# Query rotation summed in PSUM, odd heads' sine product on VectorE, all key rotations in the query stage

**Trace summary.** One profiled execution on the slowest core, in us unless ns is written; L12 is line 12 of the kernel. 1 busy time (PEld: TensorE's weight loads), 2 busy tenths in 40 slices (PEclk: granted clock), 3 DMA queues, 4 the chain that ended last, 5 costly groups with the idle time before them and its releaser, 6 DMA issues. The chain is left out here.

```text
span 490.0 us, 7906 instructions; the slowest of 8 cores (487.1 to 490.0 us)
## 1 busy us (share of the span) xinstructions
PE 418.0 (85%) x2709; PEld 313.6 (64%) x2709; DVE 328.1 (67%) x637; ACT 219.8 (45%) x596; POOL 200.6 (41%) x186
## 2 busy tenths in 40 slices
PE   0794888973797899899799999999999997778996
PEld 0562334531364566666587898999999886556885
DVE  4206999998199868676236877777777778653342
ACT  1142344432364447465145455655644554425432
POOL 2159656589399500200015546444554443211000
PEclk9996999998659599999999999999999999999999
DMA  7930226000155000000040005003000300000001
GB/s 181 177 72 0 75 57 190 1 1 0 49 174 195 1 1 1 0 3 1 0 194 1 1 2 194 2 1 143 15 1 1 115 1 1 2 0 1 1 1 43
DMA packets 14074, 23.27 MB, mean 47 GB/s; under 512 B 5673, under 2 KB 12526, under 8 KB 13268
## 3 DMA queue, kind: packets, MB, share of 16 engines
q1 hardware_dynamic: 12516, 21.46, 15.0%
q0 software_dynamic: 832, 1.06, 1.1%
q10 hardware_dynamic: 688, 0.26, 0.2%
HBM read 22.24 MB, written 0.52 MB: 46 GB/s over the span
## 5 line engine op out<-in xcount | busy, mean ns | idle before, releaser
L357 DVE TENSOR_TENSOR q_straight<-q_straight,q_crossed 96x512 f32<-96x512 f32 x32 | 57.3, 1828 | 15.5 <-POOL q_crossed L243 14.9
L243 POOL TENSOR_TENSOR q_crossed<-q_crossed,sin_q 96x1024 f32<-96x1024 f32 x16 | 39.8, 2488 | 22.3 <-ACT q_crossed L197 22.3
L815 POOL TENSOR_TENSOR group_low<-staging,group_high 128x512 fp32r<-128x512 f32 (+1 forms) x18 | 33.2, 1859 | 37.4 <-ACT group_high L1083 37.4
L283 PE MATMUL q_big_ps<-q_q_full,staging 128*96 128x512 f32 x64 | 32.7, 635 | 7.8 <-DVE q_straight L363 6.7
L500 PE MATMUL a_weight_ps<-ident,a_weights 128*86 128x128 f32 x192 | 30.9, 304 | 5.8 <-DVE a_weights_t L621 5.8
L556 ACT ACTIVATE a_weights<-a_score_ps,a_peak 128x257 f32<-128x257 f32 x64 | 29.6, 469 | 10.0 <-DVE a_peak L616 9.8
L197 ACT ACTIVATE q_crossed<-q_big_ps 96x1024 f32<-96x1024 f32 x16 | 16.3, 1020 | 39.2 <-DVE q_straight L357 35.3
L633 DVE TENSOR_SCALAR a_weights<-a_weights,a_inverse 128x257 f32<-128x257 f32 x64 | 32.3, 547 | 1.1
L309 PE MATMUL q_query_ps<-q_straight,q_gmap 96*64 96x512 f32 x64 | 17.4, 667 | 15.9 <-DVE q_straight L357 15.9
L69 PE MATMUL s_vg_ps<-group_low,rows_high 128*128 128x512 f32 x64 | 28.0, 438 | 1.9 <-ACT s_values L1049 1.8
L500 PEld LDWEIGHTS a_weight_ps<-ident,a_weights 128*86 128x86 f32 x192 | 21.6, 134 | 12.3 <-issue 10.5
(11 more groups left out here) (255 smaller groups left out, 1224.8 us busy)
## 6 DMA issues: line engine op xcount, KB each, us to landing
staging<-in_slot_w SPq DMA_DIRECT2D x4, 2304.0 KB, 10.9
staging<-in_wq SPq DMA_DIRECT2D x4, 512.0 KB, 12.7
fold_w<-in_xwo_t SPq DMA_DIRECT2D x1, 2048.0 KB, 13.1
staging<-in_ffn_a SPq DMA_DIRECT2D x1, 1856.0 KB, 8.2
staging<-in_wkq SPq DMA_DIRECT2D x4, 384.0 KB, 7.4
staging<-in_ffn_b SPq DMA_DIRECT2D x1, 1344.0 KB, 6.8
staging<-in_ctx POOLq DMA_DIRECT2D x2, 510.0 KB, 12.0
fold_w<-in_wqr_t SPq DMA_DIRECT2D x1, 768.0 KB, 12.1
```

Of the source, the lines that this page charges most:

```text
L243: pool.tensor_tensor(crossed[h % 2][:, :, :, :], crossed[h % 2][:, :, :, :], over_batches(rotation["sin_q"][:, :, :]), ALU.mult).then_inc( ...
L283: last = pe.matmul(big_ps[h % 2][0:QC, c, :], wkq_raw[k % 2][:, j, c * QC:(c + 1) * QC], q_full[h % 2][:, :], start=True, stop=True)
L357: last = dve.tensor_tensor(straight[h % 4][:, c, :, :], straight[h % 4][:, c, :, :], crossed[h % 2][:, 1 - c, :, :], ALU.add)
L815: pool.tensor_tensor(low, part_of(staging[m % 2], part), high.bitcast(F32), ALU.subtract).then_inc(low_ready[part], 1)
```

**Old kernel.**

| | before |
|---|---|
| median of 3 runs | 493.62 us |
| profiled execution | 491.85 us, span 490.0 us (cores 487.1 to 490.0) |
| busy: TensorE, VectorE, ScalarE, GpSimd | 418.0, 328.1, 219.8, 200.6 us |
| mean granted TensorE clock (slowest core) | 0.948 |
| query stage | from 0 to about 130 us |

**Reference program.**

```python
q_hk = (hidden_q @ Wq.T).reshape(B, S, H, K)          # B, S, D = 128, 32, 256; H, K = 16, 128
q_big = einsum('bshk,hkq->bshq', q_hk, w_kc_q)        # q: 192
q_big = q_big * cos_q + rotate_half(q_big) * sin_q    # rotate_half: the halves swapped, one negated
kv_r = kv_c * cos_k + rotate_half(kv_c) * sin_k       # kv_c: (128, 257, 64)
q_r = einsum('bshq,hqr->bhsr', q_big, W_qr)
k_r = einsum('bld,hdr->bhlr', kv_r, W_kr)
attn = softmax(einsum('bhsr,bhlr->bhsl', q_r, k_r))
ctx_c = einsum('bhsl,bld->bhsd', attn, kv_r)
ctx_lat = einsum('bhsd,hkd->bhsk', ctx_c, w_kc_kv)
out = ctx_lat.reshape(B, S, H * K) @ Wo.T
```

**Patch.** The product with the cosine is written back into q_big's PSUM buffer, and the sum reads it there. For odd heads (`own`) VectorE multiplies q_big by the sine straight from PSUM; even heads keep the copy by ScalarE and the product by GpSimd. A PSUM buffer is released by the sum (`turned_ready`). All eight groups of keys are rotated in the query stage, one in each even step; `keys` holds one copy instead of two, and the turn of the keys in `attend` becomes two matmuls with the identity where it was one transpose. The loads of weights and context are laid out in whole rows per partition and go out on one queue in a new order; the weights of a head are split five steps ahead instead of seven; a second fold of weights needs half as many waits.

```diff
+        own = range(1, H, 2)
+        keys_at = {t: t // 2 for t in range(0, H, 2)}
...
-            return t + 7 if HG <= t + 7 < H else None
+            return t + 5 if HG <= t + 5 < H else None
...
+            load_wq(0)
+            load_wkq(0)
+            load_wq(1)
+            sp.dma_start(fold_w[:, 0:NP * (CQ + CD)], w["fold"]).then_inc(s["g_loaded"], 16)
+            for k in range(2):
+                half = slice(k * B // 2, (k + 1) * B // 2)
+                sp.dma_start(raw[:, half, :, :].rearrange("p b c d -> p b (c d)"), w["ctx"][:, half, :]).then_inc(raw_loaded[k], 16)
+            load_wkq(1)
...
-            early = [n for n in range(B // 2 // KB) if n not in keys_at.values()]
-            for n in early:
-                rotate_keys(pool, s, raw, turning, rotation, keys, n * KB, n)
...
-                if at(2) is not None:
-                    h = at(2)
-                    pool.wait_ge(s["big_ready"], h + 1)
+                if at(1) is not None and at(1) not in own:
+                    h = at(1)
+                    pool.wait_ge(s["big_ready"], shared(h))
                     pool.tensor_tensor(crossed[h % 2][:, :, :, :], crossed[h % 2][:, :, :, :], over_batches(rotation["sin_q"][:, :, :]),
                                        ALU.mult).then_inc(s["crossed_ready"], 1)
...
                 if t in keys_at:
+                    pool.wait_ge(raw_loaded[keys_at[t] * KB * 2 // B], 16)
                     rotate_keys(pool, s, raw, turning, rotation, keys, keys_at[t] * KB, keys_at[t])
...
-                    until(pe, s["big_ready"], h - 1)
-                    until(pe, s["straight_ready"], h - 1)
+                    until(pe, s["turned_ready"], h - 1)
...
+                    big = big_ps[h % 2][0:QC, :, :].rearrange("p c (b s) -> p c b s", s=S)
+                    if h in own:
+                        dve.wait_ge(s["big_done"], h + 1)
+                        dve.tensor_tensor(crossed[h % 2][:, :, :, :], big, over_batches(rotation["sin_q"][:, :, :]), ALU.mult).then_inc(s["own_crossed"], 1)
+                    else:
+                        dve.wait_ge(s["big_ready"], shared(h))
+                    dve.tensor_tensor(big, big, over_batches(rotation["cos_q"][:, :, :]), ALU.mult).then_inc(s["straight_ready"], 1)
...
+                    for c in range(2):
+                        last = dve.tensor_tensor(straight[h % 4][:, c, :, :], big[:, c, :, :], crossed[h % 2][:, 1 - c, :, :], ALU.add)
+                    last.then_inc(s["turned_ready"], 1)
...
-    for e in range(2):
-        last = pool.tensor_tensor(keys[:, mine, :, e, :], direct, swap, ALU.add)
-    last.then_inc(s["keys_ready"], 1)
+    pool.tensor_tensor(keys[:, mine, :, :], direct, swap, ALU.add).then_inc(s["keys_ready"], 1)
...
-                        last = pe.transpose(turn_ps[:, c * LN:(c + 1) * LN], keys[:, b, c, :, :].rearrange("p e d -> p (e d)"), ident[0:LN, 0:LN])
+                        for e in range(2):
+                            last = pe.matmul(turn_ps[e * CD:(e + 1) * CD, c * LN:(c + 1) * LN], keys[:, b, c, :], ident[0:LN, 0:LN], start=True, stop=True)
...
-            for n in range(B // 2 // KB):
-                rotate_keys(pool, s, raw, turning, rotation, keys, B // 2 + n * KB, n)
```

More of the change, by code:

```diff
@@ L36 @@
 HG = H // PIECES
-LC, LN = 3, 86
+LC, LN, LP = 3, 86, 96
 KB = 2
@@ L91, in make_queries @@
         wq = halves("wq", [P, 2, DC, HG * HK])
-        wqr, wkr = (fold_w[0:R, lo:hi].rearrange("p (h c) -> p h c", h=H) for lo, hi in ((0, H * CQ), (H * CQ, H * (CQ + CD))))
-        gmap = sb("gmap", [QC, H, 2, CD])
+        wqr, wkr = (fold_w[:, lo:hi].rearrange("p (a c) -> p a c", a=NP) for lo, hi in ((0, NP * CQ), (NP * CQ, NP * (CQ + CD))))
+        gmap = sb("gmap", [QC, NP, 2, 2, CD])
         xt = halves("xt", [P, DC, ROWS])
@@ L105, in make_queries @@
         wq_raw, wkq_raw = ([carve(P, shape) for _ in range(2)] for shape in ([DC, HG * HK], [HG, CQ]))
-        rows = carve(P, [2, D])
+        rows = carve(P, [NT, D])
         q_full = [sb(f"q_full{n}", [P, ROWS]) for n in range(2)]
@@ L125, in make_queries, with shared @@
         block = ctx.enter_context(nc.Block())
-        HH = H // 2
         FOLD_AT = (-1, 0)
-        keys_at = {H - 5: 2, H - 3: 3}
+        FA = NP // len(FOLD_AT)
+        own = range(1, H, 2)
+        keys_at = {t: t // 2 for t in range(0, H, 2)}
+        def shared(h):
+            return sum(k not in own for k in range(h + 1))
         HQ, PQ = H // 4, NP // 4
         quarter_ps = [q_ps[0][:, :], q_ps[1][:, :], big_ps[0][:, 0, :], big_ps[0][:, 1, :]]
-        quarters_at = {H - 3: (0, 1), H - 1: (2, 3)}
+        quarters_at = {H - 3: (0, 1), H - 2: (2, 3)}
         def split_at(t):
-            return t + 7 if HG <= t + 7 < H else None
+            return t + 5 if HG <= t + 5 < H else None
         def head_weights(h, half):
@@ L156, in _, with load_wq, load_wkq @@
                 sp.dma_start(x_sb[:, i, :], tiles[i]).then_inc(x_loaded[i], 16)
-            for k in range(PIECES):
+            def load_wq(k):
                 until(sp, s["wq_low_ready"], HG * (k - 1))
                 sp.dma_start(wq_raw[k % 2], w["wq"][k]).then_inc(wq_loaded[k], 16)
+            def load_wkq(k):
                 until(sp, s["big_done"], HG * (k - 1))
[L161 to L167, removed]
+                sp.dma_start(wkq_raw[k % 2], w["wkq"][k]).then_inc(wkq_loaded[k], 16)
+            load_wq(0)
[6 more added lines that the diff above has]
+            load_wkq(1)
+            sp.dma_start(wkv[:, :, :].rearrange("p h d -> p (h d)"), w["wkv"]).then_inc(s["o_loaded"], 16)
+            load_wq(2)
+            sp.wait_ge(s["folded"], 2)
+            sp.dma_start(fold_w[:, :], w["xwo_t"]).then_inc(s["o_loaded"], 16)
+            load_wkq(2)
+            load_wq(3)
+            load_wkq(3)
             sp.wait_ge(s["o_loaded"], 32)
@@ L173, in _ @@
             act.dma_start(e_sb["b1"][:, :], w["b1"]).then_inc(s["b1_loaded"], 16)
+            act.wait_ge(x_loaded[NT - 1], 16)
             for n, to in rotation.items():
@@ L192, in step @@
                     act.activation(q_full[h % 2][:, :], q_ps[h % 2][:, :], ACT.Copy).then_inc(s["q_ready"], 1)
-                if at(2) is not None:
+                if split_at(t):
+                    h = split_at(t)
+                    act.wait_ge(wq_loaded[h // HG], 16)
+                    until(act, s["q_done"], h - 2 * HG + 1)
+                    act.activation(head_weights(h, 0), raw_weights(h), ACT.Copy).then_inc(s["wq_high_ready"], 1)
+                if at(2) is not None and at(2) not in own:
                     h = at(2)
@@ L202, in step @@
                 if t in FOLD_AT:
[L203 to L212, removed]
+                    f = FOLD_AT.index(t)
+                    act.wait_ge(s["folded"], f + 1)
+                    for e in range(2):
+                        act.activation(gmap[:, f * FA:(f + 1) * FA, e, :, :].rearrange("p a c d -> p a (c d)"),
+                                       query_ps[e][0:QC, :].rearrange("p (a x) -> p a x", a=FA), ACT.Copy).then_inc(s["fold_copied"], 1)
                 for n in quarters_at.get(t, ()):
@@ L259, in _ @@
                 for c in range(DC):
-                    last = pe.transpose(tile_ps[i][:, c * P:(c + 1) * P], rows[:, i % 2, c * P:(c + 1) * P], ident[:, :])
+                    last = pe.transpose(tile_ps[i][:, c * P:(c + 1) * P], rows[:, i, c * P:(c + 1) * P], ident[:, :])
                 last.then_inc(s["rows_turned"], 1)
@@ L285, in step @@
                 if t in FOLD_AT:
[L287 to L290, removed]
-                        for c in range(2):
[L292 to L296, removed]
+                    f = FOLD_AT.index(t)
+                    if f == 0:
+                        pe.wait_ge(s["g_loaded"], 16)
+                    until(pe, s["fold_copied"], 2 * f)
+                    for a in range(f * FA, (f + 1) * FA):
+                        for c in range(2):
+                            to = (a % FA * 2 + c) * CD
+                            for e in range(2):
+                                last = pe.matmul(query_ps[e][0:QC, to:to + CD], wqr[e * R:(e + 1) * R, a, c * QC:(c + 1) * QC], wkr[e * R:(e + 1) * R, a, :],
+                                                 start=True, stop=True)
+                    last.then_inc(s["folded"], 1)
                 if at(0) is not None and at(0) % 2 == 1:
@@ L308, in step @@
                             h = 2 * a + e
-                            last = pe.matmul(query_ps[a % 2][e * CD:(e + 1) * CD, :], gmap[:, h, c, :], straight[h % 4][:, c, :, :], start=c == 0, stop=c == 1,
+                            last = pe.matmul(query_ps[a % 2][e * CD:(e + 1) * CD, :], gmap[:, a, e, c, :], straight[h % 4][:, c, :, :], start=c == 0, stop=c == 1,
                                              skip_group_check=True)
@@ L315, in step @@
                     pe.wait_ge(s["q_ready"], H)
-                    pe.wait_ge(s["big_ready"], H - 1)
```

(65 more changed lines are left out.)

10 lines of the change are left out of this document (3 added, 7 removed).

**Estimate beforehand.** VectorE bounds the query stage before the change, TensorE after. From 493.6 us: loop -12, start -8, stage end -2, key turns +2 gives 473.6; predicted 473.5 us, range 461 to 485.

**Outcome.** Change in run time: -4.6%.

The changed kernel took 472.4 us (median of 4 runs, 469.88 to 473.22) against 495.35 us for the kernel before beside it: a ratio of 0.954, 95% interval 0.9399 to 0.9682. The forecast was 473.5 us. Slow executions, with a lower clock on some cores, are left out of the ratios but not of the medians (495.35 us has one of 529.76 us beside 492.1, 493.62 and 497.08), and of the kernel with all sine products on GpSimd, five of whose six executions were slow, only the head loop is read.

A forecast was written before the change was run, and what follows sets the result against it.

The forecast's parts named there:

- VectorE sets the pace before, TensorE after: Query-stage head loop: VectorE's work per pair of heads falls from 10.4 to 7.0 us; TensorE, at 8.5 us, then sets the pace.
- The loop 12 us shorter: Head loop of the query stage: 8.8 us a pair of heads with imperfect overlap, 12 us less over the loop.
- The start 8 us earlier: Start of the query stage: key rotations move into the loop and weights come in longer rows, together 8 us gained.
- The first reason given for the start: Before the head loop: GpSimd no longer rotates two key groups before its first sine product; part of the 8 us.
- The second reason: Loads at the start: weights come in longer rows; part of the 8 us, with no separate size.
- The end of the stage 2 us shorter: End of the query stage, at 130.53 us behind an idle TensorE: should gain about 2 us.
- the key turns 2 us dearer: Attention: six true matmuls a batch instead of three transposes, charged 2 us over sixteen batches.
- The sine product of odd heads on VectorE: Head loop: VectorE gains one sine product per odd head, estimated like the cosine product at 1.21 us.
- The way to slower: Head loop: late GpSimd sine stops TensorE; 11 us a pair, no start gain, dearer key turns: about 503 us; slower 0.03.

**Why the prediction was right, and where it was not.**

The main cause of the gain is the sum of the rotation. In the kernel before, both of its operands lay in SBUF, and it took 675 to 3567 ns, 1828 in the mean; with one operand in PSUM it takes 677 to 690 ns (slowest cores). VectorE, which had set the pace of the head loop with 19.79 us of work in 20, no longer does; TensorE does. Put alone into the kernel before, the sum in PSUM took the time from 494.57 to 478.25 us (ratio 0.9672, the whole change 0.954), and the query stage ended 16.6 us earlier, of 22.1 us for the whole change (medians of the cores).

The forecast was 473.5 us, the measurement 472.4. Point by point:

- VectorE sets the pace before, TensorE after. This held. The forecast priced the sum in PSUM by an operation of the same size that already read PSUM, at 0.675 us; it measured 0.680. VectorE's work per pair of heads then comes to 4 x 0.680 + 2 x 1.222 + 1.211 + 0.681 = 7.06 us, forecast 7.0.
- Why the sum was slow before. The forecast gave no reason for it. The sums ran at 675 ns at their shortest, as with PSUM, so the operation itself is no slower from SBUF; it stretches while GpSimd works. Of the 256 sums on the eight cores of the kernel before, the 44 during which GpSimd ran nothing took 672 to 689 ns, the 109 that lay wholly beside its operations 1011 to 2893; in the changed kernel 126 sums lay wholly beside them and took 673 to 690. Sums put back into SBUF there took 1085 ns in the mean with half of the sines on GpSimd and 1587 with all of them. This agrees with the Trainium skill, page "SBUF — State Buffer", section "Who interferes with whom": a VectorE instruction with two SBUF inputs contends with a GpSimd instruction that reads SBUF, one with at most one SBUF input does not.
- The loop 12 us shorter. It became 10.1 us shorter (78.65 to 68.55 us): 68.55 us over seven and a half pairs is 9.1 us a pair, where 8.8 was forecast. (From 10.4 to 8.8 us a pair is 12.8 us over eight pairs; the forecast took 12.) The clock has a part in the miss: from 35 to 100 us it was 0.93 to 0.98 on the eight cores. With two key groups rotated ahead of the loop it was 1.00 and the loop took 66.2 us, 8.8 us a pair, but there the loop has two rotations fewer as well.
- The start 8 us earlier. The first sum came 7.65 us earlier, but that the size held is luck: from the first query matmul to the first sum it takes 10.3 us instead of 24.15, 13.85 less, and the first query matmul itself starts 6.2 us later, which the forecast did not see.
- The first reason given for the start, that GpSimd no longer rotates two groups of keys first, holds in part. In the kernel before they did stand in the way, but GpSimd spent more time on waiting than on rotating: on the slowest core it sat idle for 15.38 us until the context had landed, rotated from 29.73 to 38.14 us and came to its first sine product at 38.82, although ScalarE's copy for it was done at 27.29. In the changed kernel that product follows the copy at once (30.0 to 32.4 us on the eight cores). With the two groups put back ahead of the loop of the changed kernel, where they start by 27.6 us, the time was the same, 472.18 us: the first sum came 2.75 us later, and the loop made up 2.35 of it.
- The second reason, that the weights come in longer rows, failed. With the short rows put back the kernel took 465.87 us, and the stage ended 5.4 us earlier: as the loads are issued in the changed kernel, the long rows cost time.
- The late first query matmul, which the forecast left out. The change makes ScalarE wait for the last tile of x before it issues the rotation tables (a line that the diff above leaves out); then ScalarE stands in the issue of a 24 KB table for 6.94 us, and only afterwards it splits the first weights. With the tables issued at once the first matmul came 7.8 us earlier, the next stage began 5.95 us earlier and the kernel took 467.74 us.
- The end of the stage 2 us shorter, the key turns 2 us dearer. The stretch from the last sum to the key turn fell from 10.15 to 5.40 us, 4.75 less. The dearer turns do not show in the time: from the key turn to the end both slowest cores take 490.0 - 130.8 = 467.8 - 108.6 = 359.2 us. Here the forecast was 2.75 us and 2 us too low in gain, in the loop 1.9 us too high: two terms were off by as much as their size, the errors partly balance, and the close total owes something to that.
- The sine product of odd heads on VectorE. The forecast counted it as a cost that VectorE can bear, and it can, but beside the sum in PSUM it shows no gain: with all sines on GpSimd the loop took 68.3 us, though at a clock of 1.00, so that a gain of one or a few us could hide there. It is in the main a substitute: where the sums lie in SBUF, moving half of the sines gives a loop of 72.8 us instead of 83.1.
- The way to slower, a PSUM buffer held until the sum is done, did not come. In the head loop of the changed kernel TensorE waited for the sums 3.0 us in all (slowest core). With the sums in PSUM put alone into the kernel before, it was busy all of the 40 us from 60 to 100.

The misses of the start do not touch the main cause. From the first sum to the key turn, all six kernels with the sum in PSUM took 71.5 to 75.05 us, whatever was done to the sines, the first keys and the loads; with the sum in SBUF it was 88.75 us in the kernel before, 78.15 in the changed kernel, and 91.15 there with all sines on GpSimd (differences of the medians in the table). In the changed kernel this stretch is TensorE's own work for the most part: it was busy 20.00 + 18.81 of the 40 us from 40 to 80. Of the 22.1 us the sum alone gave 16.6. The other 5.5 are a first sum 7.15 us earlier than with the sum alone and 1.9 us at the stage's end, less a loop that is 3.55 us longer.

Three things stay open. Of the start, the kernels do not separate the key groups taken out of GpSimd's way from the new queue and place of the context load. Why the granted clock in the loop was below 1.00 in the changed kernel and not in three of its variants is not shown. And why a table issue takes 6.94 us is not shown: the traces show only that it does so while SyncE has its loads in flight, and that it is short when it comes before most of them.

**What to carry to other kernels.**

Price an operation by its shortest instance as well as its mean: where the two are far apart (675 and 1828 ns here), something else that runs at the same time stretches it, and moving one operand to PSUM can be worth more than moving work between engines. Two remedies for one contention do not add up, so try each alone on the kernel before, and both undone together on the kernel after. Once an engine's own work sets a stage, look at when its first instruction can start, and what the first step behind it waits for: here 6 us were lost to DMA issues ahead of a small copy, unseen in the total.

**What the hardware showed that was not expected.**

- GpSimd at 19.71 us busy of 20 did not lengthen the head loop: it took 68.3 us there and 68.55 with GpSimd at 15.31, the clock being 1.00 and 0.93 to 0.98.
- The same sum, with both operands in SBUF, took 672 to 689 ns while GpSimd ran nothing and 1011 to 2893 ns wholly beside GpSimd's operations; with one operand in PSUM it took 673 to 690 ns beside them.
- The issue of a 24 KB table took 6.94 us on ScalarE's queue when SyncE had issued its loads ahead of it, 0.95 us when it came early, and 2.74 us with short rows (on the eight cores 6.9 to 8.9, 0.4 to 0.95 and 2.0 to 3.7 us). The Trainium skill, page "DMA: Bandwidth & Descriptors", section "Issuing engines are not separate DMA queues", calls the time that a sequencer takes to initiate a DMA usually small beside the DMA. Here it was not small, and the measurement decides.
- More than twice the packets (14811 against 6155) went with a shorter time, 465.87 us against 472.4, and there the first query matmul came earlier: in the changed kernel the split of the first weights waited for its engine's DMA issues, not for the bytes.
